# Projecting the first keys and values of two attentions ahead, with other moves of TensorE's work, in a four-layer kernel

## The chip, the cores and the metric

The kernel runs on one core of a Trainium2 chip. The metric is the device time of one execution in microseconds; for one core that is its time from start to end.

## The reference

The model has four layers on x of 8 batches of 256 tokens by 256 features, with a context of 8 x 256 x 256, all in float32. Each layer adds an attention and a feed-forward part, each behind a layer norm.

```python
x = x + L0_xattn(_layernorm(x), ctx, mask)      # 4 heads, 1 head of keys and values, rotary positions
x = x + L0_ffn(_layernorm(x))                   # 8 experts, the best 2 of each token
x = x + L1_xattn(_layernorm(x), ctx, ctx)       # 16 heads of 16 features
x = x + L1_ffn(_layernorm(x))                   # 8 experts, 2 passes, the second on x + 0.5 of the first's output
x = x + L2_xattn(_layernorm(x), ctx, ctx)       # mLSTM, 4 heads
x = x + L2_ffn(_layernorm(x))                   # mixing over time
x = x + L3_xattn(_layernorm(x), ctx, ctx)       # 16 heads of 16 features
x = x + L3_ffn(_layernorm(x))                   # gated experts with a capacity
# L1_xattn (L3_xattn is like it):
kh, vh = split(k @ Wk.T + bk), split(v @ Wv.T + bv)   # k and v are the context: known from the start
attn = softmax(split(q @ Wq.T + bq) @ kh.T * SCALE)
out = merge(attn @ vh) @ Wo.T + bo
```

## The kernel before, in words

X stays in SBUF through all layers. Each layer is one block of instructions for the five engines (`in_one_block`, L88, for L0, L1 and L3): first the attention's program of each engine, then the expert block's. The layers are parted by a border: every engine ends its part, the block's semaphores are cleared, all engines meet, and the next block starts (in the profile, waits that end with "PEq L70").

**The 16-head attention** (`mha_block`, L160, for L1 and L3). 8 batches (B) of 8 steps (PAIRS), one step for two heads. In step u TensorE computes scores in two layouts (`scores`, L557: L579 for the maximum, L587 transposed and 3 steps behind, BEHIND), VectorE takes row maxima (L432), TensorE turns them (L599), ScalarE takes the exponential of the transposed scores (L322), and TensorE multiplies them with the values (L614). Other work is put in a fixed step of the batch before: in step 0 the normalized x of the next batch is turned (`turn_x`, L518), in step 1 its queries are projected (`project_q`, L525), in step 2 its keys (`project_k`, also L525), in step 4 its values (`project_v`, L553); ScalarE's `keys` (L300, four evictions, even and odd heads apart) and `queries` (L315) and VectorE's `values` (L421) and `queries` (L463) take them out of PSUM. Batch 0's own projections stand at the head, ahead of step 0, in another order in L1 (with `incoming`) than in L3. In L1 `arrive` (L387) adds the rows that L0's experts left in memory, loaded by SyncE into a ring of two batches (`Handed.load`, L1744). SyncE also loads the context for each batch (L234).

**The expert block** (`moe_block`). A batch is normalized (L825), turned (`rt.turn`, L835), routed (`rt.route`, L858) and the chosen are counted (`rt.count`, L901 to L905); POOL scatters rows to the experts' regions in memory (L944). While the last batches are routed, the first tiles of experts already run by `Early`: `up` (L1104, a quarter or half of the first matrix) and `down` (L1116), placed by hand between turn, route and count. Then tiles of 128 rows run in loops: SyncE reads rows (L1302), VectorE stages them two tiles ahead (`staged`, L1531 to L1539), TensorE turns (L1674), goes up (L1695) and down (L1704), VectorE adds the bias (L1596, L1603) and POOL scatters the output (L1382). L1 has two passes, and pass 1 reads what pass 0 stored.

**L2** loads the output of L1's experts (L1739, `load_fused`) and the norm's gamma (L2343), and starts with unread matmuls and the context's turn minus its mean (`centre`, L2759). Then come gates (L2782), sums of them (`sum_up`, L2796), and the rest of the mLSTM and mixing, which ends with projections (L2868, L2875).

**Unread matmuls.** `keep_busy` (L147) issues matmuls of a constant into a bank that nothing reads:

```python
def keep_busy(pe, G, bank, n):
    for _ in range(n):
        pe.matmul(bank[:, 0:S], G.const("ident"), G.consts[:, 0:S], start=True, stop=True)
```

One matmul of 256 float32 columns shows as two records in the profile, and so does each matmul of a projection: a projection is 4 matmuls, 8 records. Before the change they stand at L0's and L1's end (12), at the head of L1 and L3 (5), before pass 1 (28), in L2's front (12 and 4) and its end (11 and 5, L151 all).

## Time and profile before

| | |
|---|---|
| median of 3 runs | 1307.86 us |
| lowest, highest | 1306.12, 1318.59 us |
| the profiled execution, its own time | 1308.29 us |
| its span, first to last instruction | 1306.5 us |
| TensorE busy | 1200.4 us (92%) |
| VectorE, ScalarE, POOL busy | 831.9, 491.5, 453.6 us |

All times in rows are microseconds from the start of the span. Busy times of TensorE are modelled ends of pipelined matmuls. The granted clock of TensorE (PEclk) is a share of its full speed. In the span, L0's experts end at 286, L1's attention runs from 294 to about 523, its expert block to 705, L2 from 714.6 to 895, L3 from 896 to the end. The execution spends 1.8 us outside its span.

### The profile page before, as it was taken

The page shows a single profiled execution, that of the slowest core. Times are in us where ns is not written, and L with a number is a line of the kernel's source. Part 1 is how long each engine was busy: PE and PEld are TensorE (multiplying, and loading weights), DVE is VectorE, ACT ScalarE, POOL GpSimd, SP SyncE. Part 2 cuts the span into 40 slices and gives each one's busy share as a digit, 9 for nine tenths or more (in the row PEclk, how much of TensorE's full clock was granted, in tenths as well). Part 3 has the DMA queues.
Part 4 walks back from the last instruction along what each step waited for, and adds up shares of the span by engine and source line. Part 5 has one row for each costly group of instructions (what it writes and reads, how often), then busy time and mean ns, then how long its engine had stood idle before and what let it go on. Part 6 is the DMA issues. An engine that isn't in the chain of part 4 may idle for free. (4 is left out here: it accounts for less than half of the span.)

```text
span 1306.5 us, 30925 instructions
## 1 busy us (share of the span) xinstructions
PE 1200.4 (92%) x9832; PEld 970.8 (74%) x9832; DVE 831.9 (64%) x2768; ACT 491.5 (38%) x1155; POOL 453.6 (35%) x460
## 2 busy tenths in 40 slices
PE   6999999998899998999998899998899998999994
PEld 5677789986566665898887677886566665899994
DVE  6888734436677777443565589864567677656663
ACT  4555421113556555211111245554555654311110
POOL 1135632224223343633222066533134342522221
PEclk9999999997999999899999899999999999999998
DMA  8400344421412101267464300000123111355633
GB/s 275 155 18 34 105 140 154 135 67 64 135 62 75 42 35 51 100 199 250 133 215 153 98 18 2 1 2 25 57 83 98 34 43 43 101 116 148 148 56 88
DMA packets 89883, 122.71 MB, mean 94 GB/s; under 512 B 11329, under 2 KB 67009, under 8 KB 89473
## 3 DMA queue, kind: packets, MB, share of 16 engines
q1 hardware_dynamic: 50880, 57.50, 14.4%
q10 hardware_dynamic: 25632, 34.85, 8.1%
q0 software_dynamic: 13248, 28.81, 7.8%
q8 instruction: 67, 1.10, 0.4%
q14 instruction: 56, 0.45, 0.1%
HBM read 82.67 MB, written 40.56 MB: 94 GB/s over the span
## 5 line engine op out<-in xcount | busy, mean ns | idle before, releaser
L432 DVE TENSOR_REDUCE mha_nmax<-bank 128x2 f32<-128x512 f32 x256 | 170.1, 686 | 115.5 <-PE bank L579 91.9
L1695 PEld LDWEIGHTS bank<-f_xT,f_up 128*128 128x128 f32 x1840 | 217.7, 192 | 10.1 <-issue 5.7
L1695 PE MATMUL bank<-f_xT,f_up 128*128 128x128 f32 x1840 | 221.6, 276 | 1.0 <-DVE f_xT L1524 0.5
L322 ACT ACTIVATE l_took<-bank 128x512 f32<-128x512 f32 x256 | 138.9, 598 | 128.0 <-PE bank L587 128.0
L579 PE MATMUL bank<-l_took,mha_q 32*128 32x256 f32 x1024 | 146.3, 402 | 33.5 <-DVE mha_nmax L432 22.9
L1704 PE MATMUL bank<-f_down,f_hT 128*128 128x256 f32 x712 | 171.1, 382 | 3.6 <-DVE f_hT L1567 1.6
L579 PEld LDWEIGHTS bank<-l_took,mha_q 32*128 32x128 f32 x1024 | 90.1, 186 | 73.3 <-DVE mha_nmax L432 45.1
L1704 PEld LDWEIGHTS bank<-f_down,f_hT 128*128 128x128 f32 x712 | 127.8, 190 | 21.2 <-DVE f_hT L1567 3.9
L587 PE MATMUL bank<-l_took 32*128 32x256 f32 x1024 | 142.8, 400 | 0.7 <-ACT l_took L322 0.7
L1382 POOL DMA_INDIRECT yout<-f_y,f_to x56 | 69.0, 1232 | 184.4 <-DVE f_y L1603 80.4
L1445 ACT ACTIVATE f_hT<-bank,f_b 128x128 f32<-128x128 f32 x126 | 39.4, 363 | 222.4 <-PE bank L1695 222.4
L944 POOL DMA_INDIRECT rows<-r_src,r_slots x96 | 95.1, 991 | 65.1 <-DVE r_slots L933 35.5
L587 PEld LDWEIGHTS bank<-l_took 32*128 32x128 f32 x1024 | 86.3, 184 | 2.2 <-issue 2.2
L1567 DVE TENSOR_SCALAR f_hT<-bank,f_b 128x128 f32<-128x128 f32 x126 | 38.4, 346 | 61.5 <-PE bank L1695 61.4
L270 POOL TENSOR_TENSOR mha_rstd<-mha_var_eps,consts 128x2 f32<-128x2 f32 x16 | 11.4, 711 | 177.0 <-DVE mha_var_eps L401 176.9
L614 PE MATMUL bank<-l_took,mha_vaug 128*32 128x256 f32 x1024 | 68.5, 385 | 0.8 <-ACT l_took L322 0.8
L1440 ACT ACTIVATE f_gate<-bank 128x256 f32<-128x256 f32 x52 | 19.4, 383 | 127.7 <-PE bank L1695 127.7
L820 POOL TENSOR_TENSOR r_rstd<-r_var_eps,consts 128x2 f32<-128x2 f32 x24 | 17.7, 737 | 140.7 <-DVE r_var_eps L814 140.7
L151 PE MATMUL bank<-consts 128*128 128x256 f32 x218 | 53.5, 400 | 9.8 <-PEq L70 9.6
L151 PEld LDWEIGHTS bank<-consts 128*128 128x128 f32 x218 | 42.7, 200 | 17.4 <-issue 11.3
L614 PEld LDWEIGHTS bank<-l_took,mha_vaug 128*32 128x32 f32 x1024 | 26.7, 109 | 32.9 <-issue 20.6
L1382 POOL DMA_INDIRECT yout<-f_z,f_to x20 | 19.2, 960 | 67.8 <-DVE f_z L1599 65.2
(339 smaller groups left out, 2435.9 us busy)
## 6 DMA issues: line engine op xcount, KB each, us to landing
f_up<-in_W ACTq DMA_DIRECT2D x23, 512.0 KB, 4.9
l_took<-rows SPq DMA_DIRECT2D x76, 132.0 KB
f_down<-in_W ACTq DMA_DIRECT2D x18, 512.0 KB, 5.9
l_took<-rows SPq DMA_DIRECT2D x21, 264.0 KB
f_up<-in_W SPq DMA_DIRECT2D x9, 512.0 KB, 5.7
ring<-yout SPq DMA_DIRECT2D x8, 512.0 KB, 4.0
mha_ctxT<-in_ctxT SPq DMA_DIRECT2D x16, 256.0 KB, 2.9
f_down<-in_W SPq DMA_DIRECT2D x6, 512.0 KB, 6.6
```

The lines of the kernel that those rows point to most:

```text
L151: pe.matmul(bank[:, 0:S], G.const("ident"), G.consts[:, 0:S], start=True, stop=True)
L322: act.activation(probT[:, n % SLOTS, :, :].rearrange("p c s -> p (c s)"), transposed_in(n)[:, :], ACT.Exp, scale=-1.0).then_inc(prob_ready, 1)
L432: vector.tensor_reduce(nmax[:, p, :, at], ps_s[n % 2][:, :].rearrange("p (k s) -> p k s", s=S), AX.X, ALU.min).then_inc(max_ready, 1)
L579: ins = pe.matmul(ps_s[j][:, part * S:(part + 1) * S], q[row:row + 32, r, p, c, at], k[row:row + 32, r, p, c, :], start=True, stop=True)
L587: ins = pe.matmul(transposed_in(2 * t + j)[:, part * S:(part + 1) * S], k[row:row + 32, r, p, c, at], q_top[row:row + 32, r, p, c, :], sta ...
L614: ins = pe.matmul(values_in(g)[32 * j:32 * j + VW, 0:S], vaug[:, b % 2, c, 4 * i + j, :], probT[:, (4 * g + j) % SLOTS, c, :], start=c == ...
L944: pool.indirect_dma_start(rows[:, :], bass.IndirectOffsetOnAxis(self.slots[:, t, k:k + 1], 0), self.src[:, t, :], None).then_inc(self.scat ...
L1382: pool.indirect_dma_start(away[:, :], bass.IndirectOffsetOnAxis(to[:, k:k + 1], 0), (z if p else y)[:, k, 0:width], None, compute_op=ALU.a ...
L1445: ins = act.activation(hT[:, m, :], ps_h[0][:, m * R:(m + 1) * R], ACT.Relu, bias=b1[:, ORDER[e], m:m + 1])
L1567: ins = vector.tensor_scalar(hT[:, m, :], ps_h[1][:, (m - 2) * R:(m - 1) * R], b1[:, ORDER[e], m:m + 1], 0.0, ALU.add, ALU.max)
L1695: ins = pe.matmul(into, up[q][i][:, c, m * P:(m + 1) * P], xT[:, c, :], start=c == 0, stop=c == DC - 1)
L1704: ins = pe.matmul(ps_y[:, 0:D], hT[:, m, :], down[q][:, m, :], start=m == 0, stop=m == HC - 1)
```

## The change

1. A class `Ahead` writes keys and values of batches 0 and 1 of both 16-head attentions to fixed PSUM banks before their blocks begin. For L1, `Handed` loads the two contexts in L0; TensorE projects keys(0) and keys(1) at L0's end, followed by 11 unread matmuls, and values(1) and values(0) at L1's start, followed by 4. For L3, keys(0), values(1), values(0) and keys(1) stand at L2's end where unread matmuls stood; 6 new ones follow the last projection, and L3's head has 7.
2. Batch 0 of both attentions no longer projects and evicts batch 1's keys and values; unread matmuls stand in its steps 2, 3, 4, 6 and 7 (`FILLS`), between turned maxima and the next scores. ScalarE and VectorE evict in another order in the head, and ScalarE writes only the half of `vaug` that holds ones. At L0's end only the ring's first batch is loaded; the second load is issued at L1's start.
3. In pass 0 of L0 and L1 VectorE forms a tile's output ahead of staging the tile after next; SyncE waits for the last marks between the passes, and 24 unread matmuls instead of 28 stand before pass 1. 17 instead of 12 stand at L1's end.
4. In L1's early tiles down(0,1) and up(2,0) stand ahead of the last batch's turn, in L3's up(1,1) and up(1,2).
5. Gamma is loaded at the end of L1, and 4 unread matmuls stand ahead of L2's first `sum_up`.

The core of the diff:

```diff
 
+class Ahead:
+
+
+    def __init__(self, nc, G, ctx, name, layer, banks):
+        self.w, self.w_landed = G.weights["w_" + layer], G.landed[layer]
+        self.bank = {item: G.PS[n] for item, n in banks}
+        self.at = {item: k + 1 for k, (item, n) in enumerate(banks)}
+        self.done = ctx.enter_context(nc.semaphore(name))
+        self.items = len(banks)
+
+    def keys(self, pe, b, source):
+        to = self.bank["k", b]
+        for m in range(DC):
+            for c in range(DC):
+                ins = pe.matmul(to[:, m * S:(m + 1) * S], self.w[:, 1, c, m * P:(m + 1) * P], source[:, c, :],
+                                start=c == 0, stop=c == DC - 1)
+        ins.then_inc(self.done, 1)
+
+    def values(self, pe, b, source):
+        to = self.bank["v", b]
+        for i in range(TPB):
+            for c in range(DC):
+                ins = pe.matmul(to[:, i * D:(i + 1) * D], source[:, c, i * P:(i + 1) * P], self.w[:, 2, c, :],
+                                start=c == 0, stop=c == DC - 1)
+        ins.then_inc(self.done, 1)
+
+    def wait(self, eng, *item):
+        eng.wait_ge(self.done, self.at[item])
+
+
+FILLS = {2: 3, 3: 3, 4: 2, 6: 2, 7: 1}
+FIRST_KEYS = ((("k", 0), 2), (("k", 1), 3), (("v", 1), 5), (("v", 0), 6))
+SECOND_KEYS = ((("k", 0), 5), (("v", 1), 1), (("v", 0), 6), (("k", 1), 7))
+
+
...
             act.copy(encT[:, :, :].rearrange("p c s -> p (c s)"), ps_x[:, :]).then_inc(encT_ready, 1)
 
+        keys(0)
         if incoming:
-            keys(0)
-            x_turned(0)
-        else:
-            x_turned(0)
-            keys(0)
+            keys(1)
+        act.activation(nmax[:, :, :, :].rearrange("p a k q -> p (a k q)"), first(2 * TPB * P), ACT.Identity,
+                       scale=0.0).then_inc(zeros_ready, 1)
+        x_turned(0)
         queries(0)
+        if not incoming:
+            keys(1)
         for u in range(LAST):
...
-            values(0)
-            queries(0)
-        else:
-            queries(0)
-            values(0)
+        vector.wait_ge(ones_ready, 1)
+        values(1)
+        for part in range(5):
+            arrive(1, part)
+        vector.wait_ge(zeros_ready, 1)
+        queries(0)
+        values(0)
         for u in range(LAST):
...
         pe.wait_ge(rt.w_landed, 32)
-        keep_busy(pe, G, ps_t[0], 5)
         if incoming:
-            project_k(0)
-            project_v(0)
-            turn_x(0)
-            project_q(0)
+            ahead.values(pe, 1, ctxT[:, 1, :, :])
+            ahead.values(pe, 0, ctxT[:, 0, :, :])
+            keep_busy(pe, G, ps_t[0], 4)
         else:
-            turn_x(0)
-            project_k(0)
-            project_q(0)
-            project_v(0)
+            keep_busy(pe, G, ps_t[0], 7)
+        turn_x(0)
+        project_q(0)
         for u in range(LAST):
             b, s = divmod(u, PAIRS)
             scores(u)
@@ -685,13 +730,13 @@
                 turn_x(b + 1)
             if s == 1 and b + 1 < B:
                 project_q(b + 1)
-            if s == 2 and b + 1 < B:
+            if s == 2 and 1 <= b < B - 1:
                 project_k(b + 1)
             if s == 3 and b >= 2:
                 if b >= 3:
                     count_chosen(b - 3)
                 turn_routed(b - 2)
-            if s == 4 and b + 1 < B:
+            if s == 4 and 1 <= b < B - 1:
                 project_v(b + 1)
             if s == 5 and b:
                 turn_outputs(b - 1, 0)
@@ -702,6 +747,8 @@
                 turn_enc(b - 1)
             if s == 7 and 0 < b < B - 1:
                 project_out(b - 1, 0)
+            if b == 0 and s in FILLS:
+                keep_busy(pe, G, ps_x, FILLS[s])
         scores(LAST)
         turn_maxima(4 * B - 1)
         project_out(B - 2, 0)
...
                     if p:
                         sync.wait_ge(early.stored, early.all_stored)
                         all_stored(sync, passes[0], count)
+                        sync.wait_ge(passes[0].marked, 2 * PRIMED + count + 2)
+                        sync.sem_inc(went_on, 1)
                     else:
                         sync.wait_ge(rt.scattered, rt.all_scattered)
                 with sync.Fori(lo, hi) as j:
@@ -1327,9 +1376,9 @@
         sync.wait_ge(early.stored, early.all_stored)
         all_stored(sync, at, count)
         if leaving:
-            for b in range(2):
-                leaving.load(sync, b)
+            leaving.load(sync, 0)
         if fusing:
+            sync.dma_start(fusing.gamma[:, :], affine[:, 0:D]).then_inc(fusing.gamma_in, 16)
             for b in range(FUSED_RING):
                 fusing.load_fused(sync, b)
...
                                                        b1[:, ORDER[e], m:m + 1], 0.0, ALU.add, ALU.max)
                         ins.then_inc(at.hT_ready[1], 1)
                     xT_of(j + 1)
-                    staged(j + 2)
+                    if p or SUMMED:
+                        staged(j + 2)
                     out_to = lambda a: a[:, bass.ds(j % 2, 1), 0:D].rearrange("p o d -> p (o d)")
                     mark = lambda k: marks[:, bass.ds(j, 1), k]
                     vector.wait_ge(at.marked, 2 * PRIMED + j + 1)
@@ -1601,6 +1651,8 @@
                                                     op0=ALU.mult, op1=ALU.add).then_inc(at.y_ready, 1)
                     else:
                         vector.tensor_tensor(out_to(y), ps_y[:, 0:D], b2[:, ORDER[e], :], ALU.add).then_inc(at.y_ready, 1)
+                    if not (p or SUMMED):
+                        staged(j + 2)
 
...
             early.up(pe, 1, 0)
             early.up(pe, 1, 1)
             early.down(pe, 0, 0)
-            rt.turn(pe, B - 1)
-            early.down(pe, 0, 1)
-            rt.route(pe, B - 1)
-            early.up(pe, 2, 0)
+            if first:
+                rt.turn(pe, B - 1)
+                early.down(pe, 0, 1)
+                rt.route(pe, B - 1)
+                early.up(pe, 2, 0)
+            else:
+                early.down(pe, 0, 1)
+                early.up(pe, 2, 0)
+                rt.turn(pe, B - 1)
+                rt.route(pe, B - 1)
             early.up(pe, 2, 1)
             rt.count(pe, B - 1)
             early.down(pe, 1, 0)
@@ -1665,7 +1723,7 @@
             if p:
                 prime(pe, at.xT_done, at.h_done, at.y_done)
                 ends = [end_of(pe, p, 0)]
-                keep_busy(pe, G, PS[7], 28)
+                keep_busy(pe, G, PS[7], 24)
 
             def transposes(j):
                 pe.wait_ge(at.staged, PRIMED + j + 1)
@@ -1705,8 +1763,11 @@
                     ins.then_inc(at.y_done, 1)
 
             each_expert(lambda e: ends[e], expert)
-        if not SUMMED:
-            keep_busy(pe, G, PS[0], 12)
+        if leaving:
+            leaving.keys(pe)
+            keep_busy(pe, G, PS[0], 11)
+        elif not SUMMED:
+            keep_busy(pe, G, PS[0], 17)
 
     early.bind(rt, WB, up, down, b1, b2, weights_landed, biases_landed, load, load_biases, lay_pads, BOOST, SUMMED)
     return Programs(sync_program, gpsimd_program, scalar_program, vector_program, tensor_program)
...
             gates(0)
             turn_z(0)
             centre(2)
+            keep_busy(pe, G, ps_s[0], 4)
             sum_up(0)
             centre(3)
             turn_g(0)
@@ -2927,11 +3005,16 @@
                 if now:
                     qk(w_, 1)
                 if w_ == B:
-                    keep_busy(pe, G, ps_x, 11)
+                    pe.wait_ge(ahead.w_landed, 16 * 2)
+                    pe.wait_ge(top_ready, B)
+                    ahead.keys(pe, 0, ctxT[:, 0, :, :])
+                    ahead.values(pe, 1, ctxT[:, 1, :, :])
+                    pe.wait_ge(h_ready, B)
+                    ahead.values(pe, 0, ctxT[:, 0, :, :])
                 if w_ >= LAG:
                     turn_f(w_ - LAG)
                 if w_ == B:
-                    keep_busy(pe, G, ps_o[0], 5)
+                    ahead.keys(pe, 1, ctxT[:, 1, :, :])
                 if now:
                     values(w_, 0)
                     values(w_, 1)
@@ -2960,6 +3043,7 @@
                     turn_x(w_ + 2)
                 if more:
                     turn_m(w_ + 1)
+            keep_busy(pe, G, ps_x, 6)
 
```

TensorE's row at the border from L0 to L1, before. L151 is an unread matmul, L525 a projection of keys (from mha_ctxT) or queries, L553 one of values, L518 x's turn, and the two branches are the border.

```order
L151 MATMUL bank<-consts 128x256 x12
L97 UNCONDITIONAL_BRANCH
L122 UNCONDITIONAL_BRANCH
L151 MATMUL bank<-consts 128x256 x5
L525 MATMUL bank<-mha_ctxT,kept_w_mha 128x256 x4
L553 MATMUL bank<-kept_w_mha,mha_ctxT 128x256 x4
L518 MATMUL bank<-consts,mha_xn 128x128 x4
L525 MATMUL bank<-mha_xnT,kept_w_mha 128x256 x4
```

And in the changed kernel, where L144 and L152 project keys and values ahead, L186 is unread, and L561 and L568 are the former L518 and L525.

```order
L144 MATMUL bank<-ctx_ring,kept_w_mha 128x256 x8
L186 MATMUL bank<-consts 128x256 x11
L97 UNCONDITIONAL_BRANCH
L122 UNCONDITIONAL_BRANCH
L152 MATMUL bank<-kept_w_mha,ctx_ring 128x256 x8
L186 MATMUL bank<-consts 128x256 x4
L561 MATMUL bank<-consts,mha_xn 128x128 x4
L568 MATMUL bank<-mha_xnT,kept_w_mha 128x256 x4
```

The keys of two batches stand ahead of the border and the values of two behind it; turn and queries now follow unread matmuls.

TensorE's row in steps 2 and 3 of L1's batch 0, before: L579 and L587 are scores in both layouts, L599 the turn of the maxima, L525 and L553 batch 1's keys and values.

```order
L525 MATMUL bank<-mha_ctxT,kept_w_mha 128x256 x4
L579 MATMUL bank<-l_took,mha_q 128x256 x2
L587 MATMUL bank<-l_took 128x256 x2
L579 MATMUL bank<-l_took,mha_q 128x256 x2
L587 MATMUL bank<-l_took 128x256 x2
L579 MATMUL bank<-l_took,mha_q 128x256 x2
L587 MATMUL bank<-l_took 128x256 x2
L579 MATMUL bank<-l_took,mha_q 128x256 x2
L587 MATMUL bank<-l_took 128x256 x2
L599 MATMUL bank<-consts,mha_nmax 128x128 x2
L553 MATMUL bank<-kept_w_mha,mha_ctxT 128x256 x4
```

And in the changed kernel (L627, L635 and L647 are the former L579, L587 and L599).

```order
L186 MATMUL bank<-consts 128x256 x3
L627 MATMUL bank<-l_took,mha_q 128x256 x2
L635 MATMUL bank<-l_took 128x256 x2
L627 MATMUL bank<-l_took,mha_q 128x256 x2
L635 MATMUL bank<-l_took 128x256 x2
L186 MATMUL bank<-consts 128x256 x3
L627 MATMUL bank<-l_took,mha_q 128x256 x2
L635 MATMUL bank<-l_took 128x256 x2
L627 MATMUL bank<-l_took,mha_q 128x256 x2
L635 MATMUL bank<-l_took 128x256 x2
L647 MATMUL bank<-consts,mha_nmax 128x128 x2
L186 MATMUL bank<-consts 128x256 x2
```

Three unread matmuls stand where the keys were, three more a step later, and two where the values were.

TensorE's row at the last turn in L1's expert block, before; L1104 is up, L1116 down, L835 the turn, L858 the routing, L901 the count.

```order
L1104 MATMUL bank<-l_took,f_up 128x128 x12
L1116 MATMUL bank<-f_down,l_took 128x256 x2
L835 MATMUL bank<-consts,r_src 128x128 x4
L1116 MATMUL bank<-f_down,l_took 128x256 x2
L858 MATMUL bank<-kept_w_route,r_xT 128x8 x4
L1104 MATMUL bank<-l_took,f_up 128x128 x8
L901 MATMUL bank<-r_chosen,r_before 128x16
```

And in the changed kernel (L1151 up, L1163 down, L882 turn, L905 routing, L948 count).

```order
L1151 MATMUL bank<-l_took,f_up 128x128 x12
L1163 MATMUL bank<-f_down,l_took 128x256 x4
L1151 MATMUL bank<-l_took,f_up 128x128 x4
L882 MATMUL bank<-consts,r_src 128x128 x4
L905 MATMUL bank<-kept_w_route,r_xT 128x8 x4
L1151 MATMUL bank<-l_took,f_up 128x128 x4
L948 MATMUL bank<-r_chosen,r_before 128x16
```

Two matmuls of down and four of up moved from behind the turn to the place ahead of it.

## Rows read from the trace of the kernel before

**Rows 1.** The line by core: span and mean granted clock.
```profile
core 0: 1306.5 us, clock 0.982
```
**Rows 2.** Windows: busy time, instructions by engine; then PEclk, DMA share, GB/s.
```profile
core 0: us, PE busy (x) PEld busy (x) DVE busy (x) ACT busy (x) POOL busy (x), PEclk, DMA share, GB/s
312.00:314.00 2.00, 2.00 (x6) 1.31 (x4) 0.70 (x2) 0.00 (x0) 1.73 (x5) 0.50 0.00 0
534.00:536.00 2.00, 2.00 (x11) 2.00 (x11) 0.66 (x3) 0.72 (x3) 1.39 (x3) 0.50 0.19 70
732.00:734.00 2.00, 0.97 (x5) 0.97 (x5) 1.32 (x5) 0.00 (x0) 1.51 (x2) 0.50 0.00 0
904.00:906.00 2.00, 2.00 (x13) 1.25 (x11) 1.31 (x4) 0.47 (x2) 2.00 (x4) 1.00 0.04 8
```
**Rows 3.** Timeline, border of L0 and L1 to the first scores.
```profile
start us, us, engine line op out<-in xcount [idle before <-releaser]
...
286.14 5.34 PE L151 MATMUL bank<-consts 128*128 128x256 f32 x24
...
291.44 0.90 SPq L1744 DMA_DIRECT2D ring<-yout  x2
...
294.26 4.08 PE L151 MATMUL bank<-consts 128*128 128x256 f32 x10 [2.77 <-PEq L70]
...
295.16 1.80 DVE L387 SCALAR_TENSOR_TENSOR X<-ring,ring_share,X 128x256 f32<-128x256 f32 x4 [8.28 <-DMA ring<-yout]
...
306.04 1.13 PE L579 MATMUL bank<-l_took,mha_q 32*128 32x256 f32 x8 [1.14 <-ACT mha_q L315]
```
**Rows 4.** Timeline, L1's batch 0: batch 1's keys, values, batch 2's queries.
```profile
317.89 1.93 ACT L300 ACTIVATE l_took<-bank,kept_v_mha,consts 128x256 f32<-128x256 f32 x4 [1.62 <-PE bank L525]
...
322.56 3.25 PE L553 MATMUL bank<-kept_w_mha,mha_ctxT 128*128 128x256 f32 x8
...
338.80 1.99 PE L525 MATMUL bank<-mha_xnT,kept_w_mha 128*128 128x256 f32 x8
```
**Rows 5.** Timeline of TensorE, L3's batch 0, the same steps.
```profile
904.98 1.13 PE L579 MATMUL bank<-l_took,mha_q 32*128 32x256 f32 x8
...
916.79 0.48 PE L579 MATMUL bank<-l_took,mha_q 32*128 32x256 f32 x2 [2.01 <-ACT l_took L322]
...
919.97 0.48 PE L579 MATMUL bank<-l_took,mha_q 32*128 32x256 f32 x2
...
922.47 0.49 PE L579 MATMUL bank<-l_took,mha_q 32*128 32x256 f32 x2 [0.36 <-DVE mha_nmax L432]
...
933.01 1.35 PE L525 MATMUL bank<-mha_xnT,kept_w_mha 128*128 128x256 f32 x5
```
**Rows 6.** Timeline, expert blocks of L1 and L3: last turn and last count.
```profile
532.40 0.66 PE L835 MATMUL bank<-consts,r_src 128*128 128x128 f32 x4 [2.00 <-DVE r_src L825]
...
539.11 0.22 PE L901 MATMUL bank<-r_chosen,r_before 128*128 128x16 bf16 x1
...
1125.52 0.66 PE L835 MATMUL bank<-consts,r_src 128*128 128x128 f32 x4 [1.48 <-DVE r_src L825]
...
1129.63 0.17 PE L901 MATMUL bank<-r_chosen,r_before 128*128 128x8 bf16 x1
```
**Rows 7.** Timeline, L1's switch of passes.
```profile
612.89 12.35 PE L151 MATMUL bank<-consts 128*128 128x256 f32 x56 [0.22 <-issue]
...
613.23 0.29 DVE L1534 COPY f_xt<-l_took 128x256 f32 x1 [1.73 <-DMA l_took<-rows]
...
623.97 0.43 DVE L1531 SCALAR_TENSOR_TENSOR f_xt<-l_took 128x256 f32<-128x256 f32 x1 [8.99 <-DMA l_took<-rows]
```
**Rows 8.** Timeline, the front of L2.
```profile
714.69 6.97 PE L151 MATMUL bank<-consts 128*128 128x256 f32 x24 [3.82 <-PEq L70]
...
718.45 0.88 DVE L2529 SCALAR_TENSOR_TENSOR ring<-ring,l_z_moments,l_gamma 128x256 f32<-128x256 f32 x2 [1.31 <-DMA l_gamma<-in_affine]
...
734.34 2.05 PE L2759 MATMUL bank<-consts,l_ctxT 128*128 128x128 f32 x8
```
**Rows 9.** Timeline, the end of L2.
```profile
891.51 1.89 PE L2875 MATMUL bank<-l_w,l_act_k 128*128 128x256 f32 x8
...
894.16 0.69 DVE L2552 TENSOR_TENSOR X<-X,l_out 128x512 f32<-128x512 f32 x1
```

115 lines of the change are left out of this document (71 added, 44 removed).

## The prediction

> **What bounds the kernel now.** I read the line by core first, then the granted clock in windows, and then the timeline around each place that the change touches. The reader is to see four things.
>
> The span is 1306.5 us at a mean granted clock of 0.982 [rows 1]. The profiled execution took 1308.3, 1.8 us beyond its span, and stands 0.03% above the median of the runs, 1307.86; the sum below starts at 1308.3.
>
> The clock is not full everywhere. L1's batch 0, L1's expert block and L2's front hold windows in which 0.50 was granted, the lower of the two levels (1.2 GHz against 2.4); L3's batch 0, the same code, has 1.00 [rows 2]. Such windows follow gaps of TensorE. At the border from L0 to L1 the unread matmuls end at 291.5 and the next begin at 294.26; ten records then take 4.08 us, where 24 took 5.34 [rows 3].
>
> What it costs is read by setting the two attentions side by side. From the first scores to batch 2's query projection, L1 takes 338.80 - 306.04 = 32.8 us [rows 3, 4], L3 takes 933.01 - 904.98 = 28.0 [rows 5]: 4.7 us for the clock and what hangs on it. Batch 1's values projection, 8 records, takes 3.25 us in L1 [rows 4]; 8 records of that width at full clock take 1.89 [rows 9].
>
> In both layers batch 0's steps are a chain of scores, maximum, scores, in which TensorE waits. Two steps are long. The one behind batch 1's keys waits 2.01 us for ScalarE's exponential, which stands behind the eviction of these keys (1.93 us, [rows 4]). The one with batch 1's values takes 919.97 - 916.79 = 3.2 us, where the next takes 922.47 - 919.97 = 2.5 [rows 5].
>
> **Term 1, from L0's end to L1's batch 1: -2.1 us.** At L0's end TensorE now projects keys(0) and keys(1) (8 matmuls, 16 records) and then 11 unread ones (22 records) in place of 12. At 5.34 / 24 = 0.22 us a record, 38 records from 286.14 end at 294.6. Before, TensorE ended at 291.5, and the last busy was SyncE with its ring loads, until 292.34; L1 began at some 294.1, 1.7 us later [rows 3]. With TensorE last and the same 1.4 to 1.7 us across, L1 begins 2.0 later. Part of it comes back: VectorE waited 1.1 us from L1's start for the ring's first batch (295.16), which will be there at once. TensorE's head is values(1), values(0) and 4 unread ones, 24 records in 5.2 us at full clock, where it was 26 in part at half. ScalarE's has one eviction of keys more, 1.93, and half of the ones less. VectorE's chain to its half of the queries is as long as before (values(1) ahead of it, values(0) now behind), so the first scores move by 2.0 - 1.1, some +0.8.
>
> Batch 0 then loses the keys and values projections of batch 1, their evictions (1.93 us of ScalarE, two instructions of VectorE), and gains 11 unread matmuls, 4.7 us at full clock, in steps where TensorE waits. By L3's rows the values step shrinks from 3.2 to 2.5, and the keys step loses what its wait has beyond an ordinary one, by my estimate 0.3: -1.0. In L1 the second window of half clock should go as well, since steps 2 to 4 are filled: 3.25 - 1.89 = 1.4 for the projection and by my estimate 0.5 for the scores around it, -1.9. The first one, around 312, comes of the gap at the border and the thin head before anything is added; I leave it. Sum 0.8 - 1.0 - 1.9 = -2.1. Ends: 0, if the unread ones cost what they displace, and 0.8 - 1.0 - 4.7 = -4.9, if L1 runs as L3.
>
> **Term 2, the early order in L1's expert block: -2.6 us.** TensorE waits 2.00 us for the last batch's normalized rows, turns them, and routes and forms first passes at half clock: 539.11 - 532.40 = 6.7 us from turn to count. L3 at full clock takes 1129.63 - 1125.52 = 4.1 [rows 6]. Now the wait holds down(0,1) and up(2,0), 4 + 8 records or 1.9 us, so the gap closes, and between route and count one part of up stands alone. If the clock stays up, the count comes 2.6 us earlier, and slots, scattered rows, their read back and pass 0 hang on it. Bounds: -1.0 (moved matmuls, clock still half) and -3.2 (0.6 more from what is at half clock behind the count).
>
> **Term 3, the switch of passes in L1: -1.6 us.** The 28 unread matmuls end at 625.2, and the rows of pass 1's first tile, read by VectorE at 623.97, were ready to be turned at 624.4: both ends are near. Pass 0's last output stood behind a staging that waited 1.73 us for a DMA [rows 7]. With the output ahead of staging the last stores, for which pass 1's reads wait, go out up to 1.7 us earlier; 24 unread matmuls end 4 x 0.44 = 1.8 earlier. The lesser counts, less a little: -1.6. Bounds: -0.5, if the reads stay (rows then at 624.4), and -2.4. Inside pass 0 the staging of two tiles ahead comes later by one instruction, with most of a tile's time in hand; gain and loss are taken as 0.
>
> **Term 4, L2's front: -2.7 us.** TensorE takes 6.97 us for 24 unread records, where full clock gives 5.34: 17 unread matmuls instead of 12 at L1's end shorten the gap before them, -1.6. Later eight records of the context's turn take 2.05 us in a window at 0.50 in which TensorE is busy 0.97 of 2.00 us [rows 2, 8]; four more unread matmuls stand in that gap, ahead of sum_up. The eight, and a like group behind them, would take half: -1.6, some of it hidden. Gamma's load is issued ahead of L2, so VectorE loses a wait of 1.31 us on which TensorE wasn't waiting: 0; the added issue on SyncE before the border costs +0.5. Bounds 0 and -3.5.
>
> **Term 5, L3: -0.9 us.** At L2's end 16 real matmuls stand for 16 unread ones, at no price. Six new ones follow the last projection, which ends at 893.4: 12 records, 2.6 us, to 896.0, against VectorE's last instruction until 894.85 [rows 9]. L3 so starts 0.8 later. In its head TensorE has 8 matmuls of projection less and 2 unread ones more, 12 records or 2.6 us, but x's copy on ScalarE waits behind keys(0), 1.93, with half of the ones less; I take the first scores 0.3 us earlier, ends -1.3 and +0.8. Batch 0 gives -1.0 as above. Its full clock was reached behind 34 records in the head, now 22; +0.4 for the chance that it slips. Bounds +4.0 and -2.6.
>
> **At nothing:** the two 256 KB context loads early in L0 and the new place of the ring's second load (covered by L0's attention and by the border), L0's expert block (one pass, so no switch), and the order of L3's expert block, where the chain of 4.1 us from turn to count stays and the wait before it is 1.48 us [rows 6]: 0 within 0.5.
>
> Sum: -2.1 - 2.6 - 1.6 - 2.7 - 0.9 = -9.9; 1308.3 - 9.9 = **1298.4 us**.
>
> The Trainium skill (TensorE: Matmul & The Clock Gate, What's actually happening) says that the throttled clock is the default and that activity releases it. The windows bear it out: a thin stretch at 0.50, a full one at 1.00. It speaks against this change too, since two attention heads lose matmuls; by that the time would be rival 1's.
>
> **Rivals.**
> 1. The heads are emptied too far, and the clock falls in both batch 0s. For it: L1's is at 0.50 now, and L3's head goes from 34 records to 22. Against it: the fills in steps 2 to 7. L1 keeps its 4.7 us (0.8 - 1.0 = -0.2), and L3 gets the same (4.7 - 1.0 - 0.3 = +3.4). Sum -0.2 - 2.6 - 1.6 - 2.7 + 3.4 = -3.7: 1304.6.
> 2. The opposite: work up to the border and 11 fills hold full clock through both. Term 1 becomes -4.9 and the 0.4 of term 5 goes, -3.2 more: 1295.2.
> 3. Unread matmuls don't hold the border, and L1 and L3 begin when the last other engine is there. The rows don't decide it: in both, TensorE's end was ahead of another's. It gives back the late start as far as VectorE's chain allows, 1.5 + 0.5: 1296.4. The Trainium skill (same page, Step-by-step: what each phase is for) says that the sequencer takes up the next instruction without waiting for a matmul to drain, which alone would lead here; no row shows it for a queue of many.
> 4. The expert block's gain is eaten, since pass 0 waits for weights or scattered rows whose transfers don't come earlier. Term 2 is 0: 1301.0.
> 5. Slower: half clock in both batch 0s, with the fills on the path. At 4.08 / 5 = 0.82 us an unread matmul, 11 take 9.0 us, where the projections took 1.89 + 3.25 = 5.1 in L1 and 3.8 in L3. L1 gets 0.8 + 3.9, L3 -0.3 + 4.7 + 5.2, together +14.3, less 6.9 of terms 2 to 4: 1315.7. It decides from the point where three unread matmuls (1.3 us at full clock, 2.5 at half) outlast a step's wait for the maximum.
> 6. The change doesn't do what it says: the fills come after a wait instead of in it. In the order they stand ahead of the scores that wait, so this is unlikely; its time is within rival 1's and the forecast's.
>
> **How the numbers follow.** Forecast 0.44, rivals 1 and 2 0.20 each, rival 3 0.05, rival 4 0.07, rival 5 0.04. The forecast's own range is 1295 to 1302. The whole, 1290 to 1305, takes in rivals 1 to 4; it cuts off rival 5, the upper part of 1, and all low ends together. A difference of 1% (below 1294.8, above 1320.9) is about what a measurement of this kernel tells from none: half of rival 2, a fifth of the forecast and a third of rival 3 lie below it, 0.22 with a little of the rest; above it only rival 5 with further losses, 0.03.
>
> **What would show it.** In the changed profile: L1's first scores near 306.9 if L0 is unchanged; no half-clock window from the third step of its batch 0 on; 4.1 us from turn to count in L1's expert block; a switch of passes 1.6 us shorter; 5.3 us for the first 24 records of L2 and no 0.50 behind them; L3's first scores within 1 us of 904.98 less the 9 us gained before, and 27 us from there to batch 2's query projection. It would be wrong if 0.50 showed in L3's batch 0, if the count still came 6 us behind the turn, or if filled steps took over 2.8 us.

## The result, and the profile after

Over 19 runs each, the changed kernel took 1306.08 us (1299.65 to 1310.19) and the kernel before 1315.03 us (1306.12 to 1321.34): ratio 0.9938, 95% interval 0.9921 to 0.9954, some 8 us less. The forecast was 1298.4 us in a range of 1290 to 1305, so the time lies 1.1 us outside the range, while the forecast's own difference, 9.9 us on 1308.3, is a ratio of 0.9924, inside the interval.

The line by core and windows of the changed kernel (columns as in [rows 1] and [rows 2]):

```profile
core 0: 1306.3 us, clock 0.985
```
```profile
312.00:314.00 2.00, 2.00 (x7) 1.17 (x7) 0.20 (x1) 0.18 (x1) 1.85 (x4) 0.50 0.00 0
496.00:498.00 2.00, 1.64 (x16) 1.21 (x16) 0.30 (x1) 0.00 (x0) 0.00 (x0) 0.55 0.03 8
534.00:536.00 2.00, 1.52 (x13) 1.33 (x12) 1.26 (x11) 1.06 (x5) 1.39 (x3) 1.00 0.22 80
732.00:734.00 2.00, 1.67 (x15) 1.65 (x15) 1.22 (x6) 0.00 (x0) 0.89 (x2) 1.00 0.00 0
906.00:908.00 2.00, 2.00 (x5) 1.64 (x6) 1.25 (x2) 0.00 (x0) 1.65 (x7) 0.50 0.00 0
```

Against [rows 2], full clock has come to L1's expert block (534) and L2's front (732). L1's batch 0 is at 0.50 still (312), and there are two new places: the end of L1's attention (496) and L3's batch 0 (906).

The border of L0 and L1 and L1's batch 0 in the timeline of the changed kernel (L144 and L152 are keys and values ahead, L186 is unread, L561 turn, L568 queries, L627 scores):

```profile
283.75 1.46 PE L1762 MATMUL bank<-f_down,f_hT 128*128 128x256 f32 x6
...
288.50 4.91 PE L186 MATMUL bank<-consts 128*128 128x256 f32 x22
295.17 3.69 PE L152 MATMUL bank<-kept_w_mha,ctx_ring 128*128 128x256 f32 x16 [1.75 <-PEq L70]
...
305.27 1.13 PE L627 MATMUL bank<-l_took,mha_q 32*128 32x256 f32 x8 [1.58 <-ACT mha_q L355]
...
310.00 3.78 PE L568 MATMUL bank<-mha_xnT,kept_w_mha 128*128 128x256 f32 x8
313.71 2.08 PE L627 MATMUL bank<-l_took,mha_q 32*128 32x256 f32 x8
...
316.20 2.70 PE L186 MATMUL bank<-consts 128*128 128x256 f32 x6
```

Against [rows 3]: the unread matmuls end at 293.4, and L1's first projection starts at 295.17, 9.96 us behind the end of L0's last down (283.75 + 1.46 = 285.21); before it was 294.26 - 286.31 = 7.95. The border comes 2.0 us later, as worked out, and the first scores only 20.06 us behind the down instead of 19.73. The query projection takes 3.78 us and three unread matmuls 2.70, against 1.99 and 1.46 at full clock: the half-clock stretch began ahead of the fills (the unread matmuls of `FILLS`) and runs through the first of them.

L1's expert block, its last turn (L882) and count (L948), against [rows 6]:

```profile
532.14 0.66 PE L882 MATMUL bank<-consts,r_src 128*128 128x128 f32 x4
...
536.19 0.18 PE L948 MATMUL bank<-r_chosen,r_before 128*128 128x16 bf16 x1 [0.67 <-DVE r_chosen L931]
```

4.05 us where it was 6.71. The switch of passes, against [rows 7]:

```profile
611.48 0.42 DVE L1653 TENSOR_TENSOR f_y<-bank,f_b 128x256 f32 x1 [0.97 <-PE bank L1762]
...
611.59 10.62 PE L186 MATMUL bank<-consts 128*128 128x256 f32 x48 [0.27 <-issue]
...
622.97 0.43 DVE L1580 SCALAR_TENSOR_TENSOR f_xt<-l_took 128x256 f32<-128x256 f32 x1 [10.79 <-DMA l_took<-rows]
...
623.45 0.44 PE L1732 MATMUL bank<-consts,f_xt 128*128 128x128 f32 x2 [1.24 <-DVE f_xt L1580]
```

The 24 unread matmuls end at 622.2, but the transpose runs at 623.45 and waits for VectorE, which waited 10.79 us for rows from memory. They came 11.5 us behind the last output (611.48); SyncE's read of them was issued 8.7 us behind it, at 620.2. In the kernel before the same distance is 9.4 us in the first trace and 11.2 in the second:

```profile
614.56 0.42 DVE L1603 TENSOR_TENSOR f_y<-bank,f_b 128x256 f32 x1
...
610.94 0.42 DVE L1603 TENSOR_TENSOR f_y<-bank,f_b 128x256 f32 x1
...
622.18 0.42 DVE L1531 SCALAR_TENSOR_TENSOR f_xt<-l_took 128x256 f32<-128x256 f32 x1 [10.82 <-DMA l_took<-rows]
```

The first line is of the first trace (its rows were read at 623.97), the other two of the second. In the changed kernel the rows set the switch. L2's front, against [rows 8]:

```profile
715.53 5.42 PE L186 MATMUL bank<-consts 128*128 128x256 f32 x24 [2.58 <-PEq L70]
...
717.90 0.87 DVE L2606 SCALAR_TENSOR_TENSOR ring<-ring,l_z_moments,gamma 128x256 f32<-128x256 f32 x2
...
733.02 1.14 PE L2836 MATMUL bank<-consts,l_ctxT 128*128 128x128 f32 x8
```

24 unread records take 5.42 us instead of 6.97, the wait for gamma is gone, and the eight records of the context's turn take 1.14 instead of 2.05. The first of these did not repeat; the second trace of the changed kernel has:

```profile
708.76 6.98 PE L186 MATMUL bank<-consts 128*128 128x256 f32 x24 [2.47 <-PEq L70]
```

One trace of each kernel doesn't do here. The table sets stretches side by side; each number is the difference of two times in a timeline (transpose: first and last of the pass; L2's first: its first context turn; for a last down, the scores' end and the last projection the end is taken, for all else the start), for three traces of the kernel before (the first is the one that the prediction read) and two of the changed one. The spans are 1306.5, 1309.1 and 1314.3 us, and 1306.3 and 1300.5.

```
us                                       before            after
L0's last down's end to L1's scores      19.7 19.7 19.7    20.1 20.1
first scores to batch 1          (L1)    27.9 28.1 28.0    27.1 24.2
batch 1 to the scores' end       (L1)   182.5 182.5 182.5  184.1 184.2
scores' end to last turn                 16.0 16.0 16.0    15.7 15.7
last turn to last count                   6.7  6.6  6.8     4.05 4.05
last count to pass 0                     14.1 14.2 14.0    13.5 13.5
pass 0, first to last transpose          57.3 57.2 57.4    59.5 58.0
last transpose to pass 1's first         14.6 14.3 14.9    14.3 14.7
pass 1's first to L2's first             96.4 95.7 97.9    97.3 96.0
L2's first to its first q-k products     19.2 19.8 19.8    16.9 16.9
from there to its last projection       152.8 152.8 152.8  153.2 153.2
last projection to L3's first scores     11.6 12.4 12.4    11.5 11.5
first scores to batch 1          (L3)    23.2 26.5 26.4    23.8 25.4
batch 1 to the scores' end       (L3)   182.3 182.4 182.3  184.0 182.4
scores' end to the end                  196.1 197.0 197.2  196.3 195.6
```

Two things are to be seen. The gains of the expert block (last turn to last count) and of L2's front (to its first q-k products) repeat: 2.6 to 2.7 and 2.3 to 3.0 us. The batches 0, the ends of the attentions and the passes differ by 1.5 to 3.3 us between traces of one kernel. And the kernel before lost 3.3 us more in L3's batch 0 in its other traces than in the first.

### The profile page after: what moved, and what is told of

It reads as the page before. It is cut to its first block and busy times, and to the rows that moved or that the text cites. A ratio compares the mean times of both kernels' runs of the same rounds, so it can differ in the third digit from the quotient of the medians.

```text
span 1306.3 us, 31048 instructions
## 1 busy us (share of the span) xinstructions
PE 1207.2 (92%) x9866; PEld 972.5 (74%) x9866; DVE 829.5 (63%) x2768; ACT 490.2 (38%) x1155; POOL 454.8 (35%) x460
## 5 line engine op out<-in xcount | busy, mean ns | idle before, releaser
L627 PE MATMUL bank<-l_took,mha_q 32*128 32x256 f32 x1024 | 148.5, 407 | 29.0 <-DVE mha_nmax L474 20.7
L635 PE MATMUL bank<-l_took 32*128 32x256 f32 x1024 | 144.6, 404 | 0.7 <-ACT l_took L362 0.7
L627 PEld LDWEIGHTS bank<-l_took,mha_q 32*128 32x128 f32 x1024 | 91.1, 187 | 69.8 <-DVE mha_nmax L474 40.1
L1431 POOL DMA_INDIRECT yout<-f_y,f_to x56 | 69.1, 1234 | 184.3 <-DVE f_y L1653 80.2
L635 PEld LDWEIGHTS bank<-l_took 32*128 32x128 f32 x1024 | 87.3, 186 | 2.2 <-issue 2.2
L186 PE MATMUL bank<-consts 128*128 128x256 f32 x252 | 60.8, 389 | 4.2 <-PEq L70 3.9
L186 PEld LDWEIGHTS bank<-consts 128*128 128x128 f32 x252 | 47.0, 193 | 12.7 <-issue 6.8
L662 PEld LDWEIGHTS bank<-l_took,mha_vaug 128*32 128x32 f32 x1024 | 27.1, 110 | 34.1 <-issue 22.1
```

Source lines behind the costliest of these rows:

```text
L627: ins = pe.matmul(ps_s[j][:, part * S:(part + 1) * S], q[row:row + 32, r, p, c, at], k[row:row + 32, r, p, c, :], start=True, stop=True)
L635: ins = pe.matmul(transposed_in(2 * t + j)[:, part * S:(part + 1) * S], k[row:row + 32, r, p, c, at], q_top[row:row + 32, r, p, c, :], sta ...
L662: ins = pe.matmul(values_in(g)[32 * j:32 * j + VW, 0:S], vaug[:, b % 2, c, 4 * i + j, :], probT[:, (4 * g + j) % SLOTS, c, :], start=c == ...
L1431: pool.indirect_dma_start(away[:, :], bass.IndirectOffsetOnAxis(to[:, k:k + 1], 0), (z if p else y)[:, k, 0:width], None, compute_op=ALU.a ...
```

## The experiments

A "low" or half clock means a granted clock of 0.50. Ratios are to the kernel before, run on the same chip. Each expectation names two theories, or a theory and a rival; the text behind it says which the run bears out.

**A second and a third trace of the kernel before, and a second of the changed one.** No edit.

> The kernel before, unchanged, for a second trace. Theory A (the change's own mechanisms set the difference): L1 from first scores to batch 1's first step again 27.9 us, the last turn to count in L1's expert block 6.7 us, pass 0 of L1 57.3 us from first to last transpose, no low clock in the steady part of either attention. Theory B (where the clock falls differs from execution to execution of the same kernel): at least one of these four stretches differs by over 1.5 us from the first trace, and low-clock stretches stand in other places.

> The kernel before, unchanged, for a third trace, since its first one had a mean granted clock of 0.982 and its timed runs have 0.977. Theory: what differs is L3's head and batch 0, 34.7 us from L2's last projection to batch 1 in the first trace, 38.9 in the second; I expect 36 to 39 here, L1's stretch from L0's last down to batch 1 again 47.6 to 47.8, last turn to count 6.7. Rival: the half-clock time is spread over places that no change touches, and these three are as in the first trace.

> The changed kernel, unchanged, for a second trace. Theory A (the pattern of the clock belongs to the kernel's borders): L1 from first scores to batch 1's first step 27.1 us, as in three traces with 11 unread matmuls at L0's end or the fills aside 29.4, and ratio 0.994. Theory B (the pattern differs by execution): L1's batch 0 anywhere from 23.5 to 28; L3's anywhere from 22.2 to 26.7 in both theories, as it already differed by 2.9 us between two traces with the same code.

Measured: ratios 1.000 (0.9978 to 1.0022), 0.9991 (0.9959 to 1.0023) and 0.9943 (0.9914 to 0.9972); the stretches are in the table. In the four stretches that the first expectation named, the kernel before repeats (theory A); it differs in L3, which that expectation did not name: 34.7 us from L2's last projection to batch 1 in the first trace, 38.9 and 38.9 in the others. The ten timed runs of the second had a mean granted clock of 0.977, the trace that the prediction read 0.982; the 19 runs of the changed kernel have 0.984, its trace 0.985. The changed kernel's L1 batch 0 took 27.1 and then 24.2 us: theory B.

**Without the unread matmuls in batch 0.**

```diff
-FILLS = {2: 3, 3: 3, 4: 2, 6: 2, 7: 1}
+FILLS = {}
```

> The changed kernel without the unread matmuls in batch 0 of the two attentions (FILLS empty). Theory A (they keep the clock up): the low stretch in L1's batch 0 gets longer than the changed kernel's 10.2 us, and batch 0 of L1 takes over 28.5 us from first scores to batch 1's first step (27.1 with them), L3's over 25 (23.8 with them). Rival (they only fill waits; the thin steps 0 and 1 ahead of them decide the clock): L1 26.5 to 27.5, L3 within 1 us of 23.8, time the same within 2 us.

Measured: ratio 0.9972 (0.9948 to 0.9996); batch 0 of L1 29.4 us, of L3 25.4. A timeline of L1's batch 0, steps 3 to 5:

```profile
318.22 0.80 PE L627 MATMUL bank<-l_took,mha_q 32*128 32x256 f32 x2 [1.54 <-DVE mha_nmax L474]
...
321.71 0.80 PE L627 MATMUL bank<-l_took,mha_q 32*128 32x256 f32 x2 [1.40 <-DVE mha_nmax L474]
...
325.53 0.80 PE L627 MATMUL bank<-l_took,mha_q 32*128 32x256 f32 x2 [1.12 <-DVE mha_nmax L474]
```

Scores stand at 0.80 us where 0.48 is full clock, and a step takes 3.5 to 3.8 us instead of 2.5 to 2.8. By its bounds this is theory A in L1, and in L3 just past 25. But a batch 0 as a whole doesn't settle it. Another kernel without these unread matmuls (nf_early_back, below) took 27.0 us in L1, inside the rival's range, and the changed kernel took 25.4 in L3 too, in its second trace. The steps settle it. Each number below is the time from the start of the first step named to the start of the one behind the last:

```
us                                          steps 4 to 6    steps 0 to 2
with the fills (13 traces), L1              8.2 in all      9.0 to 14.3
the same traces, L3                         8.2 in all      8.6 to 13.0
no_fills, L1 and L3                         11.5, 11.5      11.6, 8.6
nf_early_back, L1 and L3                    10.1, 11.5      11.5, 8.6
the kernel before, three traces, L1         10.2 in all     11.8 to 11.9
the same, L3                                8.5 10.2 10.2   8.7 10.3 10.3
```

Two of the starts in nf_early_back, which has half clock there too:

```profile
319.37 0.48 PE L627 MATMUL bank<-l_took,mha_q 32*128 32x256 f32 x2 [1.40 <-DVE mha_nmax L474]
...
322.73 0.80 PE L627 MATMUL bank<-l_took,mha_q 32*128 32x256 f32 x2 [1.12 <-DVE mha_nmax L474]
```

In steps 4 to 6 the fills held full clock in every trace, which is worth 1.9 to 3.3 us to an attention. In steps 0 to 2, of which only the last has fills, the clock falls in some traces and not in others, and that is where the batches 0 differ. In L3 both kernels without fills kept full clock there, and six of the thirteen traces with them lost it; no run shows why. The timed runs go the same way as steps 4 to 6: 0.9972 and 0.9968 without fills, against 0.9938, with a mean granted clock of 0.979 instead of 0.984, though the intervals overlap a little. The fills pay, and more than they cost.

**Fewer unread matmuls at the borders.** First both, then each alone:

```diff
             leaving.keys(pe)
-            keep_busy(pe, G, PS[0], 11)
+            keep_busy(pe, G, PS[0], 4)
...
                 if more:
                     turn_m(w_ + 1)
-            keep_busy(pe, G, ps_x, 6)
```

> The changed kernel with 4 unread matmuls instead of 11 at L0's end and none instead of 6 at L2's end. Theory A (unread matmuls hold the border): L1's first projection comes up to 2 us earlier after L0's last down (SyncE's ring load ends about 1 us before TensorE's end, so 1.0 to 1.5), L3's head 0.8 earlier. The clock then falls in the heads: first scores in L1 19 to 20.5 us after L0's last down (20.05 with them). Rival (a border does not wait for unread matmuls): the gap from L0's last down to L1's first instruction unchanged within 0.2.

> The changed kernel with 4 unread matmuls instead of 11 at L0's end, L2's end unchanged. Theory A (the shorter border and an early fall of the clock in the head are what made the kernel with both ends short 0.2% faster): L1 from L0's last down to first scores 19.6, batch 0 of L1 near 23.7, ratio 0.992 to 0.993. Theory B (that was one execution's luck): batch 0 of L1 near 27, ratio 0.994.

> The changed kernel without the 6 unread matmuls at L2's end, L0's end unchanged. Theory A: from L2's last projection to L3's first scores 10.6 us instead of 11.5, and L3's batch 0 22.2; ratio 0.993. Theory B: head 10.6 too, since VectorE ends before TensorE with the 6 there, but batch 0 of L3 between 22.2 and 26.7, and ratio within 0.001 of 0.994.

Measured: ratios 0.9915 (0.9891 to 0.9938), 0.9959 (0.9936 to 0.9981) and 0.9953 (0.993 to 0.9976). The head of L1 in the first:

```profile
289.04 1.89 PE L186 MATMUL bank<-consts 128*128 128x256 f32 x8
293.13 3.69 PE L152 MATMUL bank<-kept_w_mha,ctx_ring 128*128 128x256 f32 x16 [2.20 <-PEq L70]
...
299.60 0.66 PE L561 MATMUL bank<-consts,mha_xn 128*128 128x128 f32 x4 [1.05 <-DVE mha_xn L293]
300.93 3.25 PE L568 MATMUL bank<-mha_xnT,kept_w_mha 128*128 128x256 f32 x8 [0.68 <-ACT mha_xnT L347]
305.38 1.13 PE L627 MATMUL bank<-l_took,mha_q 32*128 32x256 f32 x8 [1.20 <-ACT mha_q L355]
```

L1's first projection starts 293.13 - 285.75 = 7.4 us behind the end of L0's last down (which ended 3.3 us ahead of the first row) instead of 10.0, so unread matmuls do hold the border: 7 fewer (14 records of 0.22 us, 3.1) bring it 2.6 us forward. Little of it arrives: the first scores come at 19.6 (both short), 19.1 (L0's alone), 20.06 (L2's alone), since turn and queries wait for VectorE and ScalarE, and the queries here took 3.25 us at half clock. L1's batch 0 took 23.7, 27.9 and 25.1 us, L3's 22.2, 25.3 and 25.1, and L3's head 10.6, 11.5 and 12.2. The kernel with both short did best (four runs); with each alone the batches 0 fell where the changed kernel's do, 24 to 28: theory B. What a shorter border gives by itself is 0.4 to 0.9 us each; in l2_end_0 L3's head took 12.2, where both theories had 10.6, since the clock fell in it.

**The last turn and its surroundings.** The order of L1's early tiles undone, then the order alone in the kernel before:

```diff
             early.down(pe, 0, 0)
-            early.down(pe, 0, 1)
-            early.up(pe, 2, 0)
             rt.turn(pe, B - 1)
+            early.down(pe, 0, 1)
             rt.route(pe, B - 1)
+            early.up(pe, 2, 0)
```

> The changed kernel with the last turn in L1's expert block again ahead of down(0,1) and up(2,0). Theory A (the order alone closes the gap that lets the clock fall): 6.7 us from turn to count instead of 4.05, pass 0 starts 14.1 after the turn and not 13.5, ratio higher by 0.002 to 0.003. Rival (other parts of the change keep the clock up there): 4.1 to 4.5 us, ratio the same.

> The kernel before with only the early order of L1's expert block changed (down(0,1) and up(2,0) ahead of the last turn). Undoing it in the changed kernel did nothing: 4.1 us from turn to count. Theory A (the order suffices by itself, since it closes the wait): 4.1 us here, pass 0 starts 17.6 us after the turn instead of 20.8, ratio 0.997 to 0.998. Theory B (what counts is when the attention ends relative to the windows of the clock, and the order does nothing): 6.0 to 6.7 us as in the kernel before, ratio 1.000 within its interval.

Measured: undone, 4.11 us from turn to count and 13.5 to pass 0, ratio 0.9937 (0.9916 to 0.9958): the rival. Alone, 4.06 us and 15.2 to pass 0 (a half-clock stretch comes 4.2 us behind the turn), ratio 1.0013 (0.9989 to 1.0036). Theory A held for the 4.1 us and missed the rest: it had 17.6 us from turn to pass 0, where 19.2 were measured against 20.8 in the kernel before, and a ratio of 0.997 to 0.998. So the order can close the gap but isn't what the changed kernel needs. Then the order undone without the fills, and the staging moved back, alone and with the order, and the moved staging (with SyncE's wait for the last marks) in the kernel before:

```diff
                     xT_of(j + 1)
-                    if p or SUMMED:
-                        staged(j + 2)
+                    staged(j + 2)
...
-                    if not (p or SUMMED):
-                        staged(j + 2)
```

> The changed kernel without the unread matmuls in batch 0 and with the last turn of L1's expert block back ahead of down(0,1) and up(2,0). In the traces with those unread matmuls a half-clock stretch stands at the end of L1's attention, in the one without them it doesn't, and undoing the order with them in place left 4.1 us from turn to count. Theory A (the order matters where no such stretch precedes): 6.0 to 6.8 us. Theory B (some other part holds the clock at the turn, whatever the order): 4.0 to 4.5 us.

> The changed kernel with the staging of the tile after next ahead of the output again in pass 0, 24 unread matmuls kept. Theory A (the moved staging made pass 0 of L1 2.2 us longer, 57.3 to 59.5 from first to last transpose, and saves 1.6 at the switch): pass 0 back to 57.3, the gap of the switch (last transpose of pass 0 to the first of pass 1) from 14.3 to about 14.6 or more. Rival (the 2.2 us are late DMAs that differ by execution): pass 0 anywhere between 57 and 60, the switch 14.3 to 15.

> The changed kernel with both undone: the staging of the tile after next ahead of the output again, and the last turn of L1's expert block ahead of down(0,1) and up(2,0). In the traces with the moved staging the last turn stands 15.66 us behind the end of the scores, in those with the old one 16.01, whatever the order. Theory A (TensorE's wait of 2.0 us ahead of the turn lets the clock fall, and either the order or the 0.35 us is enough to prevent it): the turn at 16.01 and 6.0 to 6.8 us from turn to count. Theory B (something else in the changed kernel holds the clock there): 4.1 us.

> The kernel before with only the staging of pass 0 moved behind the output, and SyncE's wait for the last marks. Theory A: the last turn 15.66 us behind the end of the scores and 4.1 us from turn to count, though the order is the old one; pass 0 starts 17.6 us behind the turn instead of 20.8; ratio 0.997 to 0.998. Theory B: 15.66 or 16.01, and 6.0 to 6.8 us; ratio 1.000. In both the switch of passes stays at 14.2 to 15.1 us.

Measured, as the last turn and the count in TensorE's timeline. The third trace of the kernel before:

```profile
532.30 0.65 PE L835 MATMUL bank<-consts,r_src 128*128 128x128 f32 x4 [2.01 <-DVE r_src L825]
...
539.06 0.22 PE L901 MATMUL bank<-r_chosen,r_before 128*128 128x16 bf16 x1
```

The changed kernel with both edits undone (both_back):

```profile
531.84 1.08 PE L882 MATMUL bank<-consts,r_src 128*128 128x128 f32 x4 [2.00 <-DVE r_src L872]
...
537.54 0.17 PE L948 MATMUL bank<-r_chosen,r_before 128*128 128x16 bf16 x1
```

The kernel before with the moved staging (staging_only):

```profile
532.67 0.66 PE L835 MATMUL bank<-consts,r_src 128*128 128x128 f32 x4 [1.65 <-DVE r_src L825]
...
536.78 0.17 PE L901 MATMUL bank<-r_chosen,r_before 128*128 128x16 bf16 x1
```

And the kernel before with the early order (early_only):

```profile
532.30 0.66 PE L835 MATMUL bank<-consts,r_src 128*128 128x128 f32 x4 [0.25 <-DVE r_src L825]
...
536.36 0.18 PE L901 MATMUL bank<-r_chosen,r_before 128*128 128x16 bf16 x1 [0.67 <-DVE r_chosen L884]
```

The number to read is the wait ahead of the turn. With the old order and a wait of 2.0 us the count comes 6.6 to 6.8 us later in three traces of the kernel before and 5.70 in both_back, with a half-clock stretch at the turn. With the old order and 1.65 us it comes after 4.11 in early_back, nf_early_back and staging_only. With the new order the wait is 0.25 or less and the count comes after 4.05 or 4.06 in every trace, with either staging. So each of the two edits is enough for these 4.1 us: theory A in both_back and staging_only, theory B in nf_early_back. both_back's 5.70 is below the 6.0 that theory A named, since its stretch was half as long. The ratios, in the order of the expectations, were 0.9968 (0.9939 to 0.9996), 0.995 (0.993 to 0.997), 0.9958 (0.9939 to 0.9978) and 0.9979 (0.9962 to 0.9995). The 0.35 us lie in one gap of VectorE ahead of the last batch's statistics, 1.52 us in the kernel before and 1.17 in staging_only, in which it waits for no engine that the profile shows. SyncE's new wait isn't the reason, since staging_back and both_back keep it and have the longer gap. Why the moved staging shortens it, with the same instructions of VectorE around it, stays open, and so does why 0.35 us should decide over the clock.

For pass 0 itself, from first to last transpose, six traces with the old staging have 57.2 to 57.7 us, fourteen with the moved one 57.1 to 60.9, five of them over 58.0: a mean of 58.0 against 57.4. Those five lie 0.6 to 3.5 us above the old staging's mean; with such a spread a cost isn't shown. Staging_back (57.7, with a switch of 14.9) tells its two theories apart no better. The switch took 14.3 to 14.9 us with the old and 14.2 to 15.7 with the moved staging: no gain.

**12 unread matmuls before pass 1.**

```diff
-                keep_busy(pe, G, PS[7], 24)
+                keep_busy(pe, G, PS[7], 12)
```

> The changed kernel with 12 unread matmuls instead of 24 before pass 1. Theory A (rows read from memory release the switch of passes, so term 3 of the prediction had nothing to gain there): from pass 0's last transpose to pass 1's first 14.2 to 15.1 us as in all traces so far, with TensorE idle 5 us more; the clock may then fall at pass 1's start and cost 1 to 2 us there. Theory B (the unread matmuls end last): the switch gets shorter, down to 11 us.

Measured: ratio 0.9941 (0.9917 to 0.9965). The timeline of the switch:

```profile
606.99 5.44 PE L186 MATMUL bank<-consts 128*128 128x256 f32 x24 [0.51 <-issue]
...
618.42 0.42 DVE L1580 SCALAR_TENSOR_TENSOR f_xt<-l_took 128x256 f32<-128x256 f32 x1 [10.44 <-DMA l_took<-rows]
...
618.90 0.69 PE L1732 MATMUL bank<-consts,f_xt 128*128 128x128 f32 x2 [6.47 <-DVE f_xt L1580]
```

TensorE is done at 612.4 and stands idle 6.47 us for rows, and the switch is 14.9 us, as ever. Theory A. With 28 unread matmuls these did end last in two of five traces, by 0.6 us in the first of the kernel before and by 1.1 in staging_only; in the other three, and in all with 24, the rows did.

**L2's front undone.**

```diff
-            keep_busy(pe, G, PS[0], 17)
+            keep_busy(pe, G, PS[0], 12)
...
             centre(2)
-            keep_busy(pe, G, ps_s[0], 4)
             sum_up(0)
```

> The changed kernel with 12 unread matmuls at L1's end instead of 17 and none ahead of L2's first sum_up; gamma stays loaded early. Theory A (term 4 of the prediction): from L2's first centre to its first scores' products 19.2 to 19.8 us as before instead of 16.85, and the first 24 unread records 6.9 us instead of 5.3; ratio higher by 0.002. Rival (gamma's early load gives the gain): 16.9 to 17.5.

Measured: 19.7 us from L2's first to its first q-k products, as in the kernel before and 2.9 more than in the changed one; ratio 0.9953 (0.993 to 0.9977). Theory A; gamma's early load gave none of it. Which of the two edits gave it, the 17 unread matmuls or the 4, wasn't separated. The first 24 unread records took 8.15 us, where theory A had 6.9. That part of the front swings: with 17 unread matmuls at L1's end they took 5.4 us in eight traces and 7.0 to 7.1 in six, with 12 there 7.0 to 8.4 in all six, never 5.4. The whole way from the end of L1's last down to L2's first q-k products is 35.0, 35.7 and 37.0 us in the kernel before, 32.0 and 33.5 in the changed one, and 37.4 here.

**More unread matmuls in the heads, then at the ends of the attentions, then with short borders.**

```diff
         turn_x(0)
+        keep_busy(pe, G, ps_t[0], 1)
         project_q(0)
+        keep_busy(pe, G, ps_t[0], 3)
         for u in range(LAST):
             b, s = divmod(u, PAIRS)
             scores(u)
+            if u == 0:
+                keep_busy(pe, G, ps_t[0], 3)
...
                 keep_busy(pe, G, ps_x, FILLS[s])
+            if b == B - 1 and s in (1, 2):
+                keep_busy(pe, G, ps_x, s + 1)
```

> The changed kernel with 1 more unread matmul between x's turn and the query projection, 3 between that and the first scores, and 3 behind the first scores, in both attentions. Theory (the thin head lets the clock fall at L1's first steps, in all eight traces of the changed kernel's kind, and the fills behind it come too late): no half clock in L1's batch 0, 22 to 23 us from first scores to batch 1 instead of 24 to 28, the same in L3 (21.9 to 26.6 without), first scores up to 0.5 later; ratio 0.989 to 0.992. Rival (the clock falls all the same, or the fills push the first steps): batch 0 over 25 us in one of the two, ratio 0.993 or more.

> As head_fills, with 2 and 3 more unread matmuls in steps 1 and 2 of the attentions' last batch, where TensorE is busy 3.75 of 6 us. Theory (the half clock 86 us behind step 32 falls on this thin stretch): no half clock at the end of either attention, from step 32 to step 63 98.0 us in both layers instead of 99.7; ratio 0.002 below head_fills's 0.991. Rival (the unread matmuls delay the steps there, or the clock falls elsewhere): over 99 us in one of them.

> head_end_fills with 4 instead of 11 unread matmuls at L0's end and none instead of 6 at L2's end. Theory (with the heads filled, the matmuls at the ends only lengthen the borders): L0's last down to L1's first scores 19.2 to 19.6 instead of 20.06, L2's last projection to L3's first scores 10.6 to 10.8 instead of 11.5, the batches 0 at 22.7; ratio 0.001 below head_end_fills. Rival (the longer gap lets the clock fall in the heads, as once in the kernel without L2's six): a head over 21 or over 12, ratio the same or higher.

Measured: ratios 0.9908 (0.9873 to 0.9944), 0.9881 (0.9852 to 0.991) and 0.9866 (0.9831 to 0.9901), medians 1299.4, 1298.5 and 1297.4 us, of four, six and six runs. L1's head with its fills:

```profile
304.30 1.46 PE L186 MATMUL bank<-consts 128*128 128x256 f32 x6
306.06 1.13 PE L627 MATMUL bank<-l_took,mha_q 32*128 32x256 f32 x8 [0.29 <-issue]
307.12 1.56 PE L186 MATMUL bank<-consts 128*128 128x256 f32 x6
308.52 0.60 PE L561 MATMUL bank<-consts,mha_xn 128*128 128x128 f32 x4
309.05 1.13 PE L627 MATMUL bank<-l_took,mha_q 32*128 32x256 f32 x8
310.11 1.99 PE L568 MATMUL bank<-mha_xnT,kept_w_mha 128*128 128x256 f32 x8
```

The queries of batch 1 take 1.99 us at 310.11, where they took 3.78 (310.00 in the changed kernel's timeline above), and both batches 0 take 22.6 or 22.7 us in all three kernels, with no half clock, against 23.7 to 29.4 in L1 and 22.1 to 26.6 in L3 in the others. The first scores don't come later (20.06 us). Windows over the thin stretch at the attention's end, in head_fills:

```profile
488.00:494.00 6.00, 3.75 (x46) 2.35 (x50) 3.40 (x9) 2.44 (x5) 3.15 (x3) 0.87 0.01 3
494.00:500.00 6.00, 4.51 (x51) 2.17 (x47) 4.43 (x16) 3.02 (x6) 1.12 (x2) 0.84 0.00 0
```

And the same windows in head_end_fills:

```profile
488.00:494.00 6.00, 5.54 (x60) 3.66 (x60) 4.61 (x12) 2.46 (x6) 3.15 (x3) 1.00 0.02 4
494.00:500.00 6.00, 4.81 (x62) 2.71 (x60) 4.54 (x17) 2.81 (x7) 1.08 (x1) 1.00 0.00 0
```

TensorE's 3.75 busy of 6.00 us become 5.54, the clock stays at 1.00, and batch 1 to the scores' end takes 182.6 us in L1 and 182.4 in L3, not 184.2 and 184.1. With short borders L1's first scores come at 19.0 us instead of 20.06, but L3's head took 12.25, not under 11, since the clock fell in it: the theory for L1, the rival for L3. The three kernels' intervals overlap one another; the last two lie below the changed kernel's, so what the ends and the short borders add to the heads is read from their stretches and not from the ratios. In the last one the clock also fell just behind L1's last count, and from there to pass 0 it took 15.2 us instead of 13.5.

## Why the prediction was right and wrong

- **The start of the sum.** The step that failed was the first: the profiled execution "stands 0.03% above the median of the runs". That was the median of three runs. Over 19 it is 1315.0, 6.7 us above the profiled execution, which had met fewer half-clock stretches than most: L3's head and batch 0 took 34.7 us in it and 38.9 in the next two. That is 4.2 of the 6.7; where the rest lies isn't shown. A sum of differences from it was applied to a level that the kernel seldom has, and the range was set around that. On 1315.0 the same 9.9 us would have given 1305.1.
- **The size of the sum.** That 9.9 forecast stands beside some 8 measured is in part luck: of five terms one came to nothing and one turned on where the clock fell, and what was not in the sum, gains of 1.0 us in the expert block and a loss of 1.6 in L1's attention, happened to offset them.
- **Term 1, -2.1.** The border came 2.0 us later as worked out, and the first scores 0.3 instead of 0.8. Batch 0 was mis-sized: -2.9 predicted; -0.7 in the first trace after, and 26.0 against 28.0, -2.0, as the mean of the eight traces that keep its 11 unread matmuls at L0's end and its fills (24.2 to 27.1). The step "the second window of half clock should go as well" held from step 3 on in all of them: steps 3 to 6 take 10.8 us instead of 13.3. What failed is the first window, around 312, of which the prediction says "I leave it": it did not stay as it was. Steps 0 to 2 took 11.8 us before and 10.6 to 13.6 after, 13.6 in the first trace. Not in the sum at all: 1.6 us given back at the end of L1's attention, in seven of these eight.
- **Term 2, -2.6.** 6.7 to 4.05 us, as forecast, and 0.6 more up to pass 0 and 0.35 ahead of the turn. The reason was half right: the early order is enough by itself for 4.1 us in the kernel before, but the moved staging, priced at nothing there, is enough too.
- **Term 3, -1.6.** Failed: 0. "The lesser counts" took both ends as moving, and only that of the unread matmuls moved. Rows read from memory end the switch, 10.8 to 12.6 us behind the last output in all later traces; the 9.4 of the first one was the exception. So was the staging's wait of 1.73 us that the new order was to take off the output: it was 0.2 and 0.7 in the other two traces of the kernel before.
- **Term 4, -2.7.** Over the whole front (from L1's last down) -2.9 and -1.5 us against the first trace, so the size was right in one trace of two. Its parts were not. The later one, -1.6 and "some of it hidden", gave 2.3 to 3.0. The -1.6 for the first 24 records came in one trace of the changed kernel and not in the other, and L2 begins 0.8 to 0.9 us later, where 0.5 was put down. Gamma's wait at 0 was right.
- **Term 5, -0.9.** Against the first trace +0.5 and +2.2; against the two others -3.6 and -2.0. The head is 0.1 to 0.9 us shorter. Batch 0 at full clock took 23.15 us before and 22.15 in four traces of kernels with the changed one's batch 0, the -1.0 that was worked out; but it depends on where the clock falls, with this change as without it. The +0.4 "for the chance that it slips" was far too small for a stretch that ranges over 4 us.
- **Rivals.** 1 is in part what happened: the clock falls in both batches 0, in L1 in each of the eight, in L3 in five, and 0.50 in L3's batch 0 was named as a sign of being wrong. 2 is what the added heads' fills reached. 3 is refuted by short_borders, 2.6 us earlier with 7 fewer unread matmuls. The sentence drawn from the Trainium skill (TensorE: Matmul & The Clock Gate, Step-by-step: what each phase is for) has the next instruction taken up while one matmul drains; the border measured here waited for a whole queue. 5 did not come but for one step: filled steps behind the second take 2.6 to 2.9 us in every trace, and step 2, whose three unread matmuls ran at half clock in the changed kernel's first trace, 5.1 there and 3.0 in the second.

The Trainium skill's rule (TensorE: Matmul & The Clock Gate, What's actually happening) is that the throttled clock is the default and activity releases it. The traces agree where unread matmuls were added: in steps 4 to 6, in the heads and at the attentions' ends 0.50 went and 1.00 came.

## What to carry to other kernels

Where a clock follows the engine's activity, take several traces of the kernel before and compare stretch by stretch: here one trace in three lay 4 us off in one place, and three runs set the level 7 us too low. Fill the thin stretch itself, ahead of where the clock falls: in batch 0 the fills kept the clock up from step 3 on, but not in the steps ahead, and the first of them ran partly at half clock. When a change moves the clock, compare step by step, since a gain in one step and a loss in another hide each other in a sum. Before pricing a wait as filled, look for the transfer that ends it: with 12, 24 or 28 unread matmuls the switch of passes took 14.2 to 15.7 us.

## What the runs showed that I had not expected

- A wait of 2.0 us or of 1.65 ahead of the same instruction went with two different times behind it, in seven traces with the old order around it (6.6 to 6.8 and 5.7 against 4.1).
- A stretch of L1's attention that ran at full clock in all three traces of the kernel before (182.5 us) fell to half clock for part of its end in ten of eleven traces with fills at its start and none at its end (183.9 to 184.3), and in staging_only, with the same instructions there. Why that depends on what other parts do wasn't settled; 5 unread matmuls there ended it.
- Pass 1 of L1 up to L2 took 92.0 to 100.9 us over 20 traces with the same instructions of the loop, more than any term of the sum.
